# Cross attention: the last key's value rows kept for a partition's own head, gathered apart and added once per tile

## The edit

The value row of the last key is stored by place in the group and loaded so that each partition gets only the row of its own head (4 x 17 elements). GpSimd's product has 68 elements in place of 272 and is written into a fifth part of the buffer of the sums. VectorE now copies the sums out of PSUM without adding. Each gather moves two pieces per partition, the own head's sum and the product, and waits for both writers; VectorE adds the two halves once a tile, in front of the division. GpSimd's product waits for the gather that frees its slot. Apart from this, in VectorE's program the two normalisations of step b = 3 now stand in front of the split of K in place of behind it.

```diff
--- before.py
+++ after.py
@@ -120,12 +120,12 @@
         CTX_PARTS = 3
         ctx_hi, ctx_lo = (sb("xa_ctx_" + n, [P, CTX_PARTS, CH, KEY_COLS], F32R) for n in ("hi", "lo"))
         ctx_last = sb("xa_ctx_last", [P, CH, BATCH])
-        v_last = sb("xa_v_last", [BATCH, HEADS, VALUE_COLS])
-        v_last_rows = sb("xa_v_last_rows", [P, BPT, HEADS, VALUE_COLS])
-        last_part = sb("xa_last_part", [P, 2, GROUPS, GROUP_HEADS, VALUE_COLS])
-
-        o_sum = sb("xa_o_sum", [P, SUM_SLOTS, GROUP_HEADS, GROUPS, VALUE_COLS])
-        o_raw = sb("xa_o_raw", [P, 2, GROUP_HEADS, GROUPS, VALUE_COLS])
+        v_last = sb("xa_v_last", [BATCH, GROUP_HEADS, GROUPS, VALUE_COLS])
+        v_last_rows = sb("xa_v_last_rows", [P, BPT, GROUPS, VALUE_COLS])
+
+        LAST_PART = GROUP_HEADS
+        o_sum = sb("xa_o_sum", [P, SUM_SLOTS, GROUP_HEADS + 1, GROUPS, VALUE_COLS])
+        o_raw = sb("xa_o_raw", [P, 2, 2, GROUP_HEADS, GROUPS, VALUE_COLS])
         inv_sum = sb("xa_inv_sum", [P, GROUP_HEADS, GROUPS])
         stats = sb("xa_stats", [P, NORM_SLOTS, 2, 6])
         var_eps, half_var, guess, product = (sb("xa_" + n, [P, NORM_SLOTS, 2]) for n in ("var_eps", "half_var", "guess", "product"))
@@ -192,6 +192,7 @@
         pT_copied = [sem(f"xa_pT_copied{c}") for c in range(2)]
         last_weighed, o_summed, inv_ready, o_ready, o_divided, values_set = (
             sem("xa_" + n) for n in ("last_weighed", "o_summed", "inv_ready", "o_ready", "o_divided", "values_set"))
+        parts_added = sem("xa_parts_added")
         o_gathered = [sem(f"xa_o_gathered{b}") for b in range(BPT)]
         o_turned, oT_copied, x_biased, out_ready, x_updated = (sem("xa_" + n) for n in ("o_turned", "oT_copied", "x_biased", "out_ready", "x_updated"))
         yn_ready, yn_turned, ynT_copied = sem("xa_yn_ready"), sem("xa_yn_turned"), sem("xa_ynT_copied")
@@ -253,6 +254,11 @@
         def weight_head(n):
             return n // BPT - FIRST_WEIGHT_TILE
 
+        def wait_gathered(engine, n):
+
+            if n >= SUM_SLOTS:
+                engine.wait_ge(o_gathered[(n - SUM_SLOTS) % BPT], 16 * GROUP_HEADS * ((n - SUM_SLOTS) // BPT + 1))
+
         block = ctx.enter_context(nc.Block())
 
         @block.sync
@@ -270,7 +276,8 @@
             def load_row(n):
                 if n >= BPT:
                     sp.wait_ge(last_weighed, n - BPT + 1)
-                sp.dma_start(v_last_rows[:, n % BPT].rearrange("p h d -> p (h d)"), g.v_last_dram[n:n + 1, :].partition_broadcast(P)).then_inc(row_loaded[n % BPT], 16)
+                sp.dma_start(v_last_rows[:, n % BPT].rearrange("p g d -> p (g d)"),
+                             g.v_last_dram[n].unsqueeze(1).to_broadcast([GROUP_HEADS, SEQ, GROUPS * VALUE_COLS])).then_inc(row_loaded[n % BPT], 16)
 
             def gather_heads(n):
 
@@ -278,8 +285,10 @@
                 if b == 0 and t >= 2:
                     sp.wait_ge(o_divided, t - 1)
                 sp.wait_ge(o_summed, n + 1)
+                sp.wait_ge(last_weighed, n + 1)
                 for j in range(GROUP_HEADS):
-                    sp.dma_start(o_raw[SEQ * b:SEQ * (b + 1), t % 2, j], o_sum[SEQ * j:SEQ * (j + 1), n % SUM_SLOTS, j]).then_inc(o_gathered[b], 16)
+                    both = slice(j, LAST_PART + 1, LAST_PART - j)
+                    sp.dma_start(o_raw[SEQ * b:SEQ * (b + 1), t % 2, :, j], o_sum[SEQ * j:SEQ * (j + 1), n % SUM_SLOTS, both]).then_inc(o_gathered[b], 16)
 
             def load_x(t):
                 if t >= X_SLOTS:
@@ -301,7 +310,7 @@
             sp.dma_start(bv[:, :], io["xa_bv"]).then_inc(late_loaded, 16)
             load_batch(BPT)
             sp.wait_ge(last_copied, 1)
-            sp.dma_start(g.v_last_dram, v_last[:, :, :].rearrange("p h d -> p (h d)")).then_inc(last_stored, 16)
+            sp.dma_start(g.v_last_dram, v_last[:, :, :, :].rearrange("p j g d -> p j (g d)")).then_inc(last_stored, 16)
             load_batch(BPT + 1)
             sp.wait_ge(last_stored, 16)
             for n in range(BPT):
@@ -388,11 +397,9 @@
             def weigh_last(n):
                 pool.wait_ge(row_loaded[n % BPT], 16 * (n // BPT + 1))
                 pool.wait_ge(probs_ready, GROUPS * (n + 1))
-                if n >= 2:
-                    pool.wait_ge(o_summed, n - 1)
-                wide = [P, GROUPS, GROUP_HEADS * VALUE_COLS]
-                nc.gpsimd.tensor_tensor(last_part[:, n % 2].rearrange("p g j d -> p g (j d)"), v_last_rows[:, n % BPT].rearrange("p (g j) d -> p g (j d)", g=GROUPS),
-                                        probs[:, n % 2, :, KEYS - 1:KEYS].to_broadcast(wide), ALU.mult).then_inc(last_weighed, 1)
+                wait_gathered(pool, n)
+                nc.gpsimd.tensor_tensor(o_sum[:, n % SUM_SLOTS, LAST_PART], v_last_rows[:, n % BPT],
+                                        probs[:, n % 2, :, KEYS - 1:KEYS].to_broadcast([P, GROUPS, VALUE_COLS]), ALU.mult).then_inc(last_weighed, 1)
 
             def split_own(own, i):
 
@@ -409,7 +416,7 @@
             for n in range(2):
                 ins = nc.gpsimd.memset(v[:, n], 1.0)
             ins.then_inc(values_set, 1)
-            nc.gpsimd.memset(v_last[:, :, :], 1.0).then_inc(values_set, 1)
+            nc.gpsimd.memset(v_last[:, :, :, :], 1.0).then_inc(values_set, 1)
             refine_rstd(0, slice(0, EARLY), slice(0, 1))
             split_ctx(0)
             split_ctx(1)
@@ -657,21 +664,22 @@
                 dve.wait_ge(pT_ready, 2 * n + 2)
                 nc.vector.tensor_copy(probsT[:, 1], ptrans[:, :]).then_inc(pT_copied[1], 1)
 
-            def sum_heads(n):
+            def copy_heads(n):
                 dve.wait_ge(o_ready, n + 1)
-                dve.wait_ge(last_weighed, n + 1)
-                if n >= SUM_SLOTS:
-                    dve.wait_ge(o_gathered[(n - SUM_SLOTS) % BPT], 16 * GROUP_HEADS * ((n - SUM_SLOTS) // BPT + 1))
-                nc.vector.tensor_tensor(o_sum[:, n % SUM_SLOTS].rearrange("p j g d -> p g j d"), heads_out, last_part[:, n % 2], ALU.add).then_inc(o_summed, 1)
+                wait_gathered(dve, n)
+                nc.vector.tensor_copy(o_sum[:, n % SUM_SLOTS, 0:LAST_PART].rearrange("p j g d -> p g j d"), heads_out).then_inc(o_summed, 1)
 
             def divide(t):
                 for b in range(BPT):
                     dve.wait_ge(o_gathered[b], 16 * GROUP_HEADS * (t + 1))
                 if t > 0:
                     dve.wait_ge(o_turned, t)
-                nc.vector.reciprocal(inv_sum[:, :, :], o_raw[:, t % 2, :, :, HEAD_DIM]).then_inc(inv_ready, 1)
+                both = o_raw[:, t % 2].rearrange("p a j g d -> p a (j g d)")
+                nc.vector.tensor_tensor(both[:, 0], both[:, 0], both[:, 1], ALU.add).then_inc(parts_added, 1)
+                dve.wait_ge(parts_added, t + 1)
+                nc.vector.reciprocal(inv_sum[:, :, :], o_raw[:, t % 2, 0, :, :, HEAD_DIM]).then_inc(inv_ready, 1)
                 dve.wait_ge(inv_ready, t + 1)
-                nc.vector.tensor_tensor(o_rows[:, :].rearrange("p (g j d) -> p j g d", g=GROUPS, j=GROUP_HEADS), o_raw[:, t % 2, :, :, 0:HEAD_DIM],
+                nc.vector.tensor_tensor(o_rows[:, :].rearrange("p (g j d) -> p j g d", g=GROUPS, j=GROUP_HEADS), o_raw[:, t % 2, 0, :, :, 0:HEAD_DIM],
                                         inv_sum[:, :, :].unsqueeze(3).to_broadcast([P, GROUP_HEADS, GROUPS, HEAD_DIM]), ALU.mult).then_inc(o_divided, 1)
 
             def add_out(t):
@@ -759,7 +767,8 @@
                     split_k(n, c)
             dve.wait_ge(last_projected, 1)
             dve.wait_ge(values_set, 2)
-            nc.vector.tensor_copy(v_last[:, :, 0:HEAD_DIM], ptrans[0:BATCH, 0:DIM].rearrange("p (h d) -> p h d", h=HEADS)).then_inc(last_copied, 1)
+            nc.vector.tensor_copy(v_last[:, :, :, 0:HEAD_DIM].rearrange("p j g d -> p g j d"),
+                                  ptrans[0:BATCH, 0:DIM].rearrange("p (g j d) -> p g j d", g=GROUPS, j=GROUP_HEADS)).then_inc(last_copied, 1)
             normalize_x(1)
             for n, t, b in tile_steps():
                 real = n < BATCHES
@@ -786,14 +795,9 @@
                     dve.wait_ge(x_updated, t)
                     find_stats([t - 1], 1, t + EARLY)
                 if 0 < n <= BATCHES:
-                    sum_heads(n - 1)
+                    copy_heads(n - 1)
                 if norms_at(t, b, 2):
                     find_moments([t + EARLY], norm_kinds(t), stats_count(t))
-                if n + 2 < BATCHES:
-                    split_k(n + 2, 0)
-                    split_k(n + 2, 1)
-                if b == 0 and is_tile(t - 1):
-                    divide(t - 1)
                 if b == 3 and is_tile(t + 2):
                     normalize_x(t + 2)
                 if b == 3 and is_other(t - 1):
@@ -801,6 +805,11 @@
                     if is_other(t - 2):
                         dve.wait_ge(yn_turned, other(t - 2) + 1)
                     normalize(t - 1, t - 1 + Y_SLOT, 1, yn, yn_ready)
+                if n + 2 < BATCHES:
+                    split_k(n + 2, 0)
```

(5 more changed lines are left out.)

## What the kernel has to compute

```python
x = x + xattn(layernorm(x), ctx, ctx, Wq, bq, Wk, bk, Wv, bv, Wo, bo)
# inside xattn, q: (64, 16, 32, 16), k and v: (64, 16, 257, 16)
scores = jnp.einsum('bhqd,bhkd->bhqk', q, k)
attn = jax.nn.softmax(scores, axis=-1)
out = jnp.einsum('bhqk,bhkd->bhqd', attn, v)
out = out.transpose(0, 2, 1, 3).reshape(query.shape[0], query.shape[1], C)
return out @ Wo.T + bo
```

## The kernel as it stood

| what | before |
|---|---|
| time of the profiled execution | 822.03 us |
| span of its slowest core (core 2), and all cores | 820.2 us, 813.6 to 820.2 us |
| TensorE busy in 200 to 300 us, 300 to 400 us, 400 to 500 us | 97.47, 97.41, 98.61 us |
| VectorE and GpSimd busy in 200 to 300 us | 72.12 and 63.69 us |
| GpSimd's product for the last key (L394), x64 | 658 ns each, 42.1 us |
| VectorE's sum (L665), x64 | 441 ns each, 28.2 us |
| loads of the last key's value rows, x64 | 136.0 KB each, 4.2 us to landing |
| gathers of heads, x256 | 8.5 KB each, 1.8 us to landing |

### Profiler output for the unedited kernel

One profiled execution on the slowest core, in us unless ns is written; L12 is line 12 of the kernel. 1 busy time (PEld: TensorE's weight loads), 2 busy tenths in 40 slices (PEclk: granted clock), 3 DMA queues, 4 the chain that ended last, 5 costly groups with the idle time before them and its releaser, 6 DMA issues. The chain is left out here.

```text
span 820.2 us, 15693 instructions; the slowest of 8 cores (813.6 to 820.2 us)
## 1 busy us (share of the span) xinstructions
PE 739.7 (90%) x5635; PEld 697.7 (85%) x5635; DVE 566.3 (69%) x1045; ACT 469.5 (57%) x1008; POOL 448.2 (55%) x642
## 2 busy tenths in 40 slices
PE   3989999999999999999999999977678989999876
PEld 2889899899999999998999999975667878988865
DVE  2666676777677776767676766635466999889773
ACT  3666667676677667676686776422233445647330
POOL 4684675674674755865757748222114547676330
PEclk9899999999999999999999999999797999999999
DMA  5342231232342233323242422100325315332000
GB/s 148 83 106 51 71 91 53 70 89 53 73 94 73 71 67 55 64 53 70 44 71 46 64 46 39 19 5 1 71 90 159 96 50 181 100 132 78 1 1 13
DMA packets 43944, 56.22 MB, mean 69 GB/s; under 512 B 17430, under 2 KB 29402, under 8 KB 43868
## 3 DMA queue, kind: packets, MB, share of 16 engines
q1 hardware_dynamic: 43868, 55.22, 27.5%
HBM read 52.63 MB, written 0.33 MB: 65 GB/s over the span
## 5 line engine op out<-in xcount | busy, mean ns | idle before, releaser
L648 DVE SCALAR_TENSOR_TENSOR xa_kT<-xa_kbank,xa_bk,xa_kT 64x258 fp32r<-64x258 f32 x256 | 124.5, 486 | 71.2 <-ACT xa_kT L511 67.3
L903 PE MATMUL xa_vbank<-xa_v,xa_probsT 128*128 128x68 f32 x1024 | 125.7, 277 | 7.7 <-DVE xa_probsT L658 6.3
L903 PEld LDWEIGHTS xa_vbank<-xa_v,xa_probsT 128*128 128x128 f32 x1024 | 121.1, 194 | 13.4 <-issue 13.0
L511 ACT ACTIVATE xa_kT<-xa_kbank,xa_bk 128x516 fp32r<-128x516 f32 x128 | 88.3, 692 | 57.2 <-PE xa_kbank L858 55.2
L366 POOL TENSOR_TENSOR xa_ctx_lo<-xa_ctx_ring,xa_ctx_hi 128x516 fp32r<-128x516 f32 x64 | 84.4, 1319 | 55.5 <-ACT xa_ctx_hi L495 55.4
L524 ACT ACTIVATE xa_probs<-xa_score,xa_neg_max 128x257 f32<-128x257 f32 x256 | 100.5, 484 | 9.7 <-DVE xa_neg_max L654 9.6
L376 POOL TENSOR_TENSOR xa_q_heads_twice<-xa_wk,xa_head_masks 128x512 fp32r<-128x512 f32 x64 | 68.7, 1093 | 51.1 <-ACT xa_q_hi L506 51.1
L654 DVE TENSOR_REDUCE xa_neg_max<-xa_score 128x2 f32<-128x514 f32 x128 | 82.4, 683 | 2.7 <-PE xa_score L885 2.7
L858 PE MATMUL xa_kbank<-xa_ctx_hi,xa_wk_hi 128*128 128x258 f32 x256 | 80.4, 314 | 4.0 <-DVE xa_kT L648 3.3
L394 POOL TENSOR_TENSOR xa_last_part<-xa_v_last_rows,xa_probs 128x272 f32<-128x272 f32 x64 | 42.1, 658 | 70.8 <-issue 52.6
L871 PE MATMUL xa_vbank<-xa_wv_hi,xa_ctx_hi 128*128 128x256 f32 x256 | 77.9, 304 | 0.1
(11 more groups left out here) (308 smaller groups left out, 2028.3 us busy)
## 6 DMA issues: line engine op xcount, KB each, us to landing
xa_ctx_ring<-in_ctxT SPq DMA_DIRECT2D x64, 258.0 KB, 3.1
xa_v_last_rows<-v_last_dram SPq DMA_DIRECT2D x64, 136.0 KB, 4.2
mo_wv_raw<-in_mo_wv SPq DMA_DIRECT2D x16, 512.0 KB, 4.1
mo_wo_raw<-in_mo_wo SPq DMA_DIRECT2D x16, 512.0 KB, 4.6
xa_o_raw<-xa_o_sum SPq DMA_DIRECT2D x256, 8.5 KB, 1.8
mo_wqk_raw<-in_mo_wqk SPq DMA_DIRECT2D x4, 512.0 KB, 3.9
mo_wv_raw<-in_ff_w SPq DMA_DIRECT2D x4, 512.0 KB, 3.8
x<-in_x SPq DMA_DIRECT2D x14, 128.0 KB, 2.9
```

The costliest lines, as they stand in the source:

```text
L511: nc.scalar.activation(kT[:, n % 2, c], kbank[c][:, 0:KEY_COLS].unsqueeze(1).to_broadcast([P, 2, KEY_COLS]), ACT.Identity, bias=bk[:, c:c ...
L648: ins = nc.vector.scalar_tensor_tensor(kT[group_rows[1 - half], n % 2, c, half], kbank[c][rows, 0:KEY_COLS], bk[rows, c:c + 1], kT[rows, n ...
L903: ins = nc.tensor.matmul(heads_out[:, gr].rearrange("p j d -> p (j d)"), probsT[:, gr // 2, 2 * kc + gr % 2], v[:, n % 2, kc, heads].rearr ...
```

## Expected

TensorE, 97 to 99 us busy of each 100, was taken as the bound: only its idle time could be won, only delays to its program could cost. Sum: 829.1 - 3 - 3 + 4.5, about 827.5 us, range 820 to 835 us.

## Timing with the edit

Change in run time: +3.0%.

The changed kernel takes 853.25 us (median of four runs, 849.56 to 854.38); the kernel before, beside it, 829.11 us. The ratio is 1.030, with a 95% interval of 1.023 to 1.038: slower, by 24 us.

What follows compares the result with a forecast made beforehand.

Steps and rivals of the forecast that it cites:

- The moved normalisations: VectorE, step 3: moved before the split of K they fill idle time, probabilities' copy up to 1 us earlier; 3 us won.
- The addition: VectorE, once a tile before the division: 0.5 us with its semaphore, not hidden; 0.3 us in each of 15 tiles, 4.5 us.
- GpSimd's shorter product for the last key: GpSimd: 272 to 68 elements takes 0.4 us a step off its backlog, which makes TensorE wait early in the stage; 3 us won.
- The gathers of doubled size: Doubled pieces would land the gather later; part of the slower end, no size of its own given.
- The slower case, 835 us: Late gather and slow addition beside GpSimd: 0.8 us and more a tile, 12 us against 6 won; slower by over 0.3%: 0.30.

Runs made afterwards that it cites:

- the gathered product alone: The changed kernel with the two normalisations put back behind the split of K, keeping the gathered product and the addition: 845.09 us, ratio 1.016 (1.009 to 1.023).

## Looking back

### Why the prediction was wrong

Forecast were 827.5 us and a range of 820 to 835 us; measured were 853.25 us. The main cause of the loss is that the change makes VectorE late for TensorE in two steps of each tile, and that TensorE, with almost no slack in this stage, then loses clock as well as time. In cross attention the idle time grew by 10.3 us and the time lost at the half clock by 16.0 us; together they are 26.3 of the 27.1 us by which the stage ends later. The two steps are of like size. The addition ahead of the division, put alone into the kernel before, cost 2.7% (848.8 against 827.6 us), and taken out of the changed kernel it ended the stage 10.5 us earlier. The normalisations moved alone cost 1.3% (840.3 against 828.8 us), and put back in the changed kernel they ended it 12.0 us earlier.

Point by point:

- **The moved normalisations, forecast as a gain of 3 us: wrong in sign.** The copy of the probabilities did come earlier, and TensorE's wait for it fell by 3 us when they were moved alone. The step that failed is that two normalisations, moved ahead of the split of K, "fill the idle time" of 1.06 us in which VectorE waited there. Their input, GpSimd's last Newton step, was not ready when VectorE fell idle (277.17 against 276.69 us in the kernel before), and GpSimd then starts a 2 us product, beside which a normalisation takes 1.11 us, not 0.76 us. With this part alone, wait and work came to 2.7 us in one step between the sum of values and the split of K, where 1.07 us had passed before (over all cores 1.06 us before and 2.56 us in the changed kernel, on average), and TensorE waited 9.3 us for late splits.
- **The addition, forecast at 0.3 us a tile and 4.5 us in all: right place, far too small.** Without it the stage ended 10.5 us earlier in the changed kernel, and 12.9 us earlier where the normalisations were back behind the split too; alone in the kernel before it made the stage end 19.8 us later. It took 0.64 us on average in place of 0.5 us, and shifted the division's product into GpSimd's split of the context, where it took 0.81 us on average in place of 0.69 us. From the last sum to the divided rows the way grew from 4.93 to 5.9 us. The Trainium skill, page SBUF — State Buffer, section "SBUF: two separate sides", says that a VectorE instruction with two SBUF inputs and a GpSimd one that reads SBUF exclude each other on a shared port pair, and that whoever starts first holds it to its end. The trace agrees: a product started 0.71 us into GpSimd's 1.52 us split took 1.09 us and ended 0.28 us after it, and that split, begun 0.05 us after an addition, was itself longer than its median of 1.28 us.
- **The lost clock: not in the sum at all.** Behind waits of 0.96 and 0.38 us in one step the granted clock of the next windows was 0.70 and 0.62, and 16 matmuls took 2.85 us in place of 1.97 us; waits of 0.57 and 0.37 us in the kernel before left it at 1.00. This is a price that a sum of instruction durations can't show, and it is larger than the idle time itself. With the idle stretch in front of the divided rows filled by spare transposes, the stage's lost clock fell from 19.7 to 11.0 us and the stage ended 5.9 us earlier; the time of that kernel was not clearly less (ratio 1.026 against 1.030). How much clock a given idle time costs stays open. The page TensorE: Matmul & The Clock Gate of the Trainium skill, Part 1, says that a gate sets the array to 1.2 or 2.4 GHz by how busy it has been; the lost clock here agrees in its direction, from 3.7 us with 16.9 us of idle time to 19.7 us with 27.2 us, but it is not set by the sum of the idle time: 26.9 us with the addition alone went with 12.4 us, and 18.3 us with the spare transposes with 11.0 us.
- **GpSimd's shorter product for the last key, forecast as a gain of 3 us: half of it.** It fell by 354 ns a step, and TensorE's wait for the query heads from 4.6 to 3.0 us.
- **The gathers of doubled size, part of the slower case: small.** They landed 0.18 us later. With them and the shorter product, but without the addition and the moved normalisations, the kernel took 833.8 us against 827.6 us (ratio 1.0045, 1.0004 to 1.0087); a loss by the gathers and a gain by the product are both in this.
- **The slower case, 835 us,** named the slow addition and the late gather, at 12 us in all: near the 15.1 us by which the stage ended later with the gathered product alone. It stayed far below 853.25 us as it left out the normalisations' loss and kept 6 us of gains.

### What to carry to other kernels

Where an engine is 97% busy, a delay of half a microsecond a tile on the engine that feeds it can cost more than it lasts: look at the granted clock around the waits that are there already, and add what another of them would lose. Before an instruction is moved into another engine's idle gap, look up when its inputs are ready, and what the engine that shares the data runs at that moment; a gap of 1.06 us could not take work that came to 2.7 us with its wait. Work on a third engine that looks off the path, such as the split of a context, sets how long an instruction beside it takes, so a small shift can cost more than the instruction that made it.

### What the runs showed that was not expected

One addition of 272 columns a tile, about 9 us of VectorE's time in all, made the kernel 21 us slower.

The granted clock of a profiled execution can also fall for a reason that does not lie in the edit. With the normalisations moved alone, and with the spare transposes, the stages behind cross attention, which no edit touched, lost 43.8 and 45.6 us of clock in place of 20.9 us and took 4.3 and 6.7 us longer. In both, every core ran there for 124 to 151 us at a granted clock of 0.81, from 540 to 559 us on; in the other six profiled executions no core has this level, and at the half level the two lost no more than the kernel before (17.4 and 20.3 us against 20.9 us). In three other executions of the first and one of the second, six to eight of the eight cores had a mean granted clock of 0.945 or more. What brings the 0.81 on stays open. Whoever compares two kernels does well to look at the granted clock stage by stage first, and to compare a stage where both have the same levels.
